# Last groups cut to the rows that exist, and the second layer's softmax chain one unit later

## What was changed

Three parts.

- First layer, last group: all operations on edges (logits, softmax steps, spread, products, message, scan, ELU) take the 392 edges that exist, not 512. Copies of the layer's output rows keep their width.
- FFN, last group: three tiles of 128 rows (384 rows, of which 272 are new) in place of four; router, hidden layer, GELU, row units, turns and stores shrink with it. In the preparation the positions of the last rows are loaded by two transfers in place of one.
- Second layer: in each body `logits` on PE comes after unit 2 (was 1) and `back` after unit 6 (was 5); on DVE the logit columns come at unit 2 (were ahead of unit 0), maximum at 3 (was 2), sum at 5 (was 4), and the copy of columns before the rows of unit 7 (was after those of 6); on ACT the exponentials at 5 (was 4), and weighing before the copy of the decay (was after it).

```diff
@@ constants
+LAST_E = E - (E // GE) * GE
+LAST_T = -(-(N - (NG - 1) * GE) // P)
+def edges_in(g):
+    return LAST_E if isinstance(g, int) and g == EG - 1 else GE
+def tiles_in(g):
+    return LAST_T if isinstance(g, int) and g == NG - 1 else TG
@@ preparation, sync engine
-            sp.dma_start(s["pnode"][:, (NG - 1) * TG:NG * TG],
-                         d["node_pos"][N - GE:N, :].rearrange("(t p) o -> p (t o)", p=P), allow_slow_non_contiguous=True).then_inc(s_pn, 16)
+            sp.dma_start(s["pnode"][:, (NG - 1) * TG:(NG - 1) * TG + LAST_T],
+                         d["node_pos"][N - LAST_T * P:N, :].rearrange("(t p) o -> p (t o)", p=P),
+                         allow_slow_non_contiguous=True).then_inc(s_pn, 16)
+            sp.dma_start(s["pnode"][:, (NG - 1) * TG + LAST_T:NG * TG],
+                         d["node_pos"][N - GE:N - LAST_T * P, :].rearrange("(t p) o -> p (t o)", p=P),
+                         allow_slow_non_contiguous=True).then_inc(s_pn, 16)
...
-            sp.wait_ge(s_pn, 32)
+            sp.wait_ge(s_pn, 48)
@@ first layer (the same cut on ACT and DVE)
             def products(g, w, m, part):
...
+                n = edges_in(g)
                 for kk in (range(0, 3), range(3, KC))[part]:
-                    mm = passes(H[m % 2][:], lambda i: s["w1s"][:, i, kk, m * P:(m + 1) * P],
-                                lambda i: xt[:, w, i, kk, :], kk == 0, kk == KC - 1)
+                    mm = passes(H[m % 2][:, 0:n], lambda i: s["w1s"][:, i, kk, m * P:(m + 1) * P],
+                                lambda i: xt[:, w, i, kk, 0:n], kk == 0, kk == KC - 1)
@@ second layer, ACT
-                    if chain and u == 4:
+                    if chain and u == 5:
                         exps(g + 2)
                     if chain and u == 7:
+                        weigh(g + 2, w)
                         decay_copy(g + 2, w)
-                        weigh(g + 2, w)
@@ second layer, DVE
             def body(g, w, nxt, chain):
-                if chain:
-                    logit_columns(g + 2, w)
                 for u in range(8):
+                    if chain and u == 2:
+                        logit_columns(g + 2, w)
                     if nxt and 2 <= u <= KC + 1:
                         low(g + 1, 1 - w, u - 2)
                     if nxt and 1 <= u <= KC:
                         scan_chunk(g + 1, 1 - w, u - 1)
+                    if chain and u == 7:
+                        columns(g + 2, w)
                     unit_rows(g, w, u)
                     if chain:
-                        if u == 2:
+                        if u == 3:
                             softmax_max(g + 2, w)
-                        if u == 4:
+                        if u == 5:
                             softmax_sum(g + 2)
-                        if u == 6:
-                            columns(g + 2, w)
                         if u == 7:
                             reciprocals(g + 2, w)
@@ second layer, PE
                     unit(g, w, u)
                     if nxt and u < KC:
                         turn(g + 1, 1 - w, u)
-                    if chain and u == 1:
+                    if chain and u == 2:
                         logits(g + 2, w)
-                    if chain and u == 5:
+                    if chain and u == 6:
                         back(g + 2)
@@ FFN (the same cut in router, gelu, scale, hidden_high and hidden_low)
             def rows_of(g, t):
             if isinstance(g, int) and g == NG - 1:
-                return bass.ds(N - GE + t * P, P)
+                return bass.ds(N - LAST_T * P + t * P if t < LAST_T else N - GE, P)
...
-                for t in range(TG):
+                for t in range(tiles_in(g)):
                     sp.wait_ge(row_out, 8 * g + 2 * t + 2)
...
-                for u in range(8):
+                for u in range(2 * tiles_in(g)):
                     unit(g, u, range(FC - 1, FC) if u < 3 else range(FC))
-                    if not last and u < 5:
+                    if not last and 3 + u < 2 * tiles_in(g + 1):
                         turn(g + 1, 3 + u)
```

More of the change, by code:

```diff
@@ L941, in logit_copy @@
                 wait(act, ab_ex, 2 * G)
-                act.activation(logit, LG[0:HEADS, :], ACT.Copy).then_inc(e_out, 1)
+                act.activation(logit[:, 0:edges_in(G)], LG[0:HEADS, 0:edges_in(G)], ACT.Copy).then_inc(e_out, 1)
             def exps(G):
                 act.wait_ge(shifted, G + 1)
-                act.activation(expo[:], expo[:], ACT.Exp).then_inc(exp_done, 1)
+                act.activation(expo[:, :, 0:edges_in(G)], expo[:, :, 0:edges_in(G)], ACT.Exp).then_inc(exp_done, 1)
             def ab_copy(g, w):
@@ L950, in ab_copy @@
                 act.wait_ge(ab_ex, 2 * g + 1)
-                act.activation(ab[:, w, 0, :], EX[:], ACT.Copy).then_inc(ab_out, 1)
+                act.activation(ab[:, w, 0, 0:edges_in(g)], EX[:, 0:edges_in(g)], ACT.Copy).then_inc(ab_out, 1)
                 act.wait_ge(ab_ex, 2 * g + 2)
-                act.activation(ab[:, w, 1, :], LG[:], ACT.Copy).then_inc(ab_out, 1)
+                act.activation(ab[:, w, 1, 0:edges_in(g)], LG[:, 0:edges_in(g)], ACT.Copy).then_inc(ab_out, 1)
             def elu(g, m):
@@ L958, in elu @@
                 wait(act, tail_done, c - 2)
-                act.activation(g1[:, m % 3, :], agg[:, m, :], ACT.Relu, bias=negb[:, m:m + 1], scale=-1.0).then_inc(neg_done, 1)
+                n = edges_in(g)
+                act.activation(g1[:, m % 3, 0:n], agg[:, m, 0:n], ACT.Relu, bias=negb[:, m:m + 1], scale=-1.0).then_inc(neg_done, 1)
                 act.wait_ge(neg_done, c + 1)
-                act.activation(g1[:, m % 3, :], g1[:, m % 3, :], ACT.Exp, scale=-1.0).then_inc(elu_done, 1)
+                act.activation(g1[:, m % 3, 0:n], g1[:, m % 3, 0:n], ACT.Exp, scale=-1.0).then_inc(elu_done, 1)
             def rows_copy(g, m):
@@ L1056, in softmax_max @@
             def softmax_max(G, W):
+                n = edges_in(G)
+                logits, shifts, top = expo[:, 1, 0:n], expo[:, 0, 0:n], run_max[:, 1:n + 1]
                 dve.wait_ge(mask_in, 16 * G + 16)
                 dve.wait_ge(e_out, G + 1)
-                dve.scalar_tensor_tensor(logit, logit, SLOPE, logit, ALU.mult, ALU.max).then_inc(chain_done, 1)
+                dve.scalar_tensor_tensor(logits, logits, SLOPE, logits, ALU.mult, ALU.max).then_inc(chain_done, 1)
                 dve.wait_ge(chain_done, STEPS * G + 1)
-                dve.tensor_tensor_scan(run_max[:, 1:GE + 1], mask[:], logit, run_max[:, 0:1],
-                                       ALU.min, ALU.max).then_inc(chain_done, 1)
+                dve.tensor_tensor_scan(top, mask[:, 0:n], logits, run_max[:, 0:1], ALU.min, ALU.max).then_inc(chain_done, 1)
@@ L1063, in softmax_max @@
                 dve.wait_ge(chain_done, STEPS * G + 2)
-                dve.tensor_tensor(expo[:, 1, :], logit, run_max[:, 1:GE + 1], ALU.subtract)
-                dve.tensor_tensor(expo[:, 0, :], run_max[:, 0:GE], run_max[:, 1:GE + 1], ALU.subtract).then_inc(chain_done, 1)
+                dve.tensor_tensor(logits, logits, top, ALU.subtract)
+                dve.tensor_tensor(shifts, run_max[:, 0:n], top, ALU.subtract).then_inc(chain_done, 1)
                 dve.wait_ge(chain_done, STEPS * G + 3)
-                dve.tensor_tensor(expo[:, 0, :], expo[:, 0, :], mask[:], ALU.min).then_inc(shifted, 1)
+                dve.tensor_tensor(shifts, shifts, mask[:, 0:n], ALU.min).then_inc(shifted, 1)
@@ L1068, in softmax_max @@
                 dve.tensor_copy(run_max[:, 0:1], run_max[:, GE:GE + 1]).then_inc(chain_done, 1)
             def softmax_sum(G):
+                n = edges_in(G)
                 dve.wait_ge(exp_done, G + 1)
                 dve.wait_ge(chain_done, STEPS * G + 4)
-                dve.tensor_tensor_scan(run_sum[:, 1:GE + 1], expo[:, 0, :], expo[:, 1, :], run_sum[:, 0:1],
+                dve.tensor_tensor_scan(run_sum[:, 1:n + 1], expo[:, 0, 0:n], expo[:, 1, 0:n], run_sum[:, 0:1],
                                        ALU.mult, ALU.add).then_inc(chain_done, 1)
@@ L1075, in softmax_sum @@
                 dve.wait_ge(chain_done, STEPS * G + 5)
-                dve.tensor_scalar(rcp, run_sum[:, 1:GE + 1], 1e-16, None, ALU.add)
-                dve.tensor_tensor(expo[:, 0, :], expo[:, 0, :], run_sum[:, 0:GE], ALU.mult).then_inc(chain_done, 1)
+                dve.tensor_scalar(rcp[:, 0:n], run_sum[:, 1:n + 1], 1e-16, None, ALU.add)
+                dve.tensor_tensor(expo[:, 0, 0:n], expo[:, 0, 0:n], run_sum[:, 0:n], ALU.mult).then_inc(chain_done, 1)
             def softmax_divide(G):
+                n = edges_in(G)
@@ L1080, in softmax_divide @@
                 dve.wait_ge(chain_done, STEPS * G + 6)
                 dve.tensor_copy(run_sum[:, 0:1], run_sum[:, GE:GE + 1])
-                dve.reciprocal(rcp, rcp).then_inc(rz, 1)
+                dve.reciprocal(rcp[:, 0:n], rcp[:, 0:n]).then_inc(rz, 1)
                 dve.wait_ge(rz, G + 1)
```

(46 more changed lines are left out.)

## What the kernel has to compute

```python
def gat_layer(x, W, a_src, a_dst, bias, src, dst, heads, out_c, concat):
    h = (x @ W).reshape(n, heads, out_c)
    al_s = jnp.einsum('nhc,hc->nh', h, a_src)
    al_d = jnp.einsum('nhc,hc->nh', h, a_dst)
    e = jax.nn.leaky_relu(al_s[src] + al_d[dst], NEG_SLOPE)
    m = jax.ops.segment_max(e, dst, num_segments=n)
    ex = jnp.exp(e - m[dst])
    z = jax.ops.segment_sum(ex, dst, num_segments=n)
    alpha = ex / (z[dst] + 1e-16)
    out = jax.ops.segment_sum(h[src] * alpha[:, :, None], dst, num_segments=n)
    ...
    return out + bias
...
h = elu(gat_layer(layernorm(x), W1, ..., heads=8, out_c=96, concat=True))
x = x + gat_layer(h, W2, ..., heads=1, out_c=768, concat=False)

xf = layernorm(x)                                  # FFN
topk_w, topk_idx = jax.lax.top_k(softmax(xf @ gate_w), 2)
topk_w = topk_w / jnp.sum(topk_w, axis=-1, keepdims=True)
combine = jnp.einsum('nk,nke->ne', topk_w, one_hot(topk_idx, 8))
h = gelu(jnp.einsum('nd,edh->enh', xf, w1) + b1)
x = x + jnp.einsum('ne,end->nd', combine, jnp.einsum('enh,ehd->end', h, w2) + b2)
```

## Baseline

| | us |
|---|---|
| time, median of 3 runs | 1771.89 (1766.87 to 1774.8) |
| the profiled execution, its own time | 1770.45 |
| its span | 1768.7 |
| PE busy | 1600.3 (90%) |
| DVE busy | 1084.9 (61%) |
| ACT busy | 650.7 (37%) |
| GpSimd busy | 709.3 (40%) |
| mean granted clock of TensorE | 0.938 |

### One profiled run, no edit

One profiled execution on the slowest core, in us unless ns is written; L12 is line 12 of the kernel. 1 busy time (PEld: TensorE's weight loads), 2 busy tenths in 40 slices (PEclk: granted clock), 3 DMA queues, 4 the chain that ended last, 5 costly groups with the idle time before them and its releaser, 6 DMA issues. The chain is left out here.

```text
span 1768.7 us, 25926 instructions
## 1 busy us (share of the span) xinstructions
PE 1600.3 (90%) x8452; PEld 1305.2 (74%) x8452; DVE 1084.9 (61%) x2315; ACT 650.7 (37%) x1116; POOL 709.3 (40%) x810
## 2 busy tenths in 40 slices
PE   7887679999999992889999958999999999999999
PEld 4443457777777771888889956888888888888888
DVE  4583657877777644556656525666556656655663
ACT  5452334544445441322222204234323423432341
POOL 7333378655566003341231014443443344334430
PEclk9899679999999995899999977999999999999999
DMA  9632012222222512232232142533443354345331
GB/s 273 171 95 81 2 55 68 79 72 72 72 72 74 90 49 87 73 107 81 89 116 81 54 154 55 177 126 116 148 164 107 118 173 137 108 137 181 108 108 72
DMA packets 100146, 185.59 MB, mean 105 GB/s; under 512 B 28112, under 2 KB 59138, under 8 KB 99956
## 3 DMA queue, kind: packets, MB, share of 16 engines
q1 hardware_dynamic: 78964, 105.87, 18.1%
q0 software_dynamic: 21120, 78.93, 15.7%
HBM read 121.54 MB, written 63.21 MB: 104 GB/s over the span
## 5 line engine op out<-in xcount | busy, mean ns | idle before, releaser
L2004 PE MATMUL f_p_row<-w1s,f_hs 128*128 128x384 f32 x1440 | 289.0, 340 | 0.0
L1563 PE MATMUL b_p_row<-w2s,b_xt 128*128 128x384 f32 x1440 | 280.4, 352 | 0.0
L1159 PE MATMUL a_p_h<-a_xt,w1s 128*128 128x512 f32 x1080 | 278.4, 409 | 0.0
L1563 PEld LDWEIGHTS b_p_row<-w2s,b_xt 128*128 128x128 f32 x1440 | 264.1, 199 | 6.9 <-issue 6.5
L1988 PE MATMUL f_p_h<-f_xt,w1s 128*128 128x512 f32 x1080 | 267.1, 398 | 0.0
L2004 PEld LDWEIGHTS f_p_row<-w1s,f_hs 128*128 128x128 f32 x1440 | 254.2, 188 | 0.4 <-DVE f_hs L1895 0.3
L1159 PEld LDWEIGHTS a_p_h<-a_xt,w1s 128*128 128x128 f32 x1080 | 203.8, 195 | 42.9 <-issue 2.2
L1988 PEld LDWEIGHTS f_p_h<-f_xt,w1s 128*128 128x128 f32 x1080 | 200.7, 189 | 46.4 <-issue 0.3
L1714 POOL DMA_INDIRECT wraw<-layer,f_stage x80 | 86.3, 1078 | 225.5 <-PE f_p_t L1952 223.0
L1839 DVE TENSOR_TENSOR f_xt<-f_p_t,f_xt 128x384 fp32r<-128x384 f32 x160 | 88.4, 553 | 114.8 <-ACT f_xt L1752 114.5
L1726 POOL TENSOR_TENSOR f_x<-f_x,wraw 128x768 f32<-128x768 f32 x76 | 138.8, 1838 | 22.1 <-DMA f_x<-in_x_dram 21.5
(11 more groups left out here) (309 smaller groups left out, 2643.0 us busy)
## 6 DMA issues: line engine op xcount, KB each, us to landing
f_x<-in_x_dram SPq DMA_DIRECT2D x80, 384.0 KB, 5.5
out_dram<-f_res SPq DMA_DIRECT2D x80, 384.0 KB, 5.8
layer<-b_rows SPq DMA_DIRECT2D x40, 384.0 KB, 2.3
layer<-a_rows SPq DMA_DIRECT2D x50, 256.0 KB, 3.0
layer<-a_rows SPq DMA_DIRECT2D x10, 260.0 KB, 2.9
o_key<-in_dst_dram SPq DMA_DIRECT2D x1, 2500.0 KB, 15.4
o_both<-in_L_gnn_W_dram SPq DMA_DIRECT2D x6, 384.0 KB, 6.2
wraw<-in_L_gnn_W_dram SPq DMA_DIRECT2D x8, 288.0 KB, 35.3
```

The costliest lines, as they stand in the source:

```text
L1159: mm = pe.matmul(out, lhs(x), rhs(y), start=start and i == 0, stop=stop and i == 2, skip_group_check=True)
L1563: mm = pe.matmul(ROW[u % 4][:, 0:HALF], xt[:, w, x, kk, t * P:(t + 1) * P], w2s[:, y, kk, h * HALF:(h + 1) * HALF], start=kk == 0 and i == ...
L2004: mm = pe.matmul(ROW[u % 3][:, 0:HALF], hs[:, x, m, t * P:(t + 1) * P], s["f2"][:, y, m, cols], start=False, stop=m == FC - 1 and i == 2, ...
```

## Forecast, written ahead of the run

PE was taken to bound all three changed stages, by its waits and matmul time. Second layer -14.5, FFN -7.9 and first layer -4 summed to -26 us from 1771.9, giving 1746; predicted 1747 us, range 1738 to 1758.

## Measured

Change in run time: -1.6%.

| | before | after |
|---|---|---|
| time, median (lowest to highest), us | 1772.95 (1766.87 to 1774.8) | 1741.36 (1736.57 to 1750.76) |
| span of the profiled execution | 1768.7 | 1737.8 |
| mean granted clock of TensorE | 0.938 | 0.941 |

The ratio of the times is 0.9839, with a 95% interval from 0.9812 to 0.9866: 28.5 us, and 31.6 us by the medians of four runs each. The forecast was 1747 us.

The account below looks back on a forecast made before the run.

Parts of the forecast that it names:

- the first two terms: Second layer: -15 - 5.5 + 3 + 3 = -14.5 us; FFN: smaller last group, -7.9 us.
- The waits for the logits: Second layer, PE waiting for gathered rows: about 15 of 17.2 us gone; the first wait, longer than 3.6, keeps some.
- The longer wait of the return transposes: Second layer: chain moves 3.59 us, PE's place only 3.24; 0.35 us more in each of eight groups, 3 us lost.
- The clock: Second layer: four slow units behind logits waits return 5.5 us in all; perhaps 2 to 4 us lost behind longer stops.
- The first layer's last group: First layer: 54 products and 18 logit matmuls at 392 columns save 3.7 us, spreads 0.4 us: -4 us.
- The FFN's last group: FFN: 66 hidden and router matmuls 3.7 us, two row units 3.5 us, two half turns 0.7 us: -7.9 us.
- The step from 512 to 392 and 384 columns: Last groups: each matmul shorter by 0.052 us at 392 columns (first layer) and 0.056 us in the FFN.
- The slower case: Second layer: longer stop before return transposes halves the clock for two units per group; 54 us lost, 1800 us; slower 0.02.

## Looking back

### Why the prediction was right

The prediction was 1747 us with a range of 1738 to 1758; the time is 1741.4. **The main cause of the 28 to 32 us is that PE no longer stands for the gathered rows in the second layer.** These waits fell from 17.2 to 4.2 us. With the second layer's part alone, all groups at full width, the kernel took 1757.5 us against 1771.5 (14.0 us, ratio 0.991); with only the logits and their columns moved by one unit, and the rest of the chain in its old place, it took 1753.4 and 1751.6 us in two measurements (ratio 0.988). The smaller last groups bring the rest, 12.6 us alone (ratio 0.993), so that the two parts are nearly of one size. 0.991 x 0.993 is the 0.984 of the whole: within their intervals, about 0.003 each way, the parts add up.

The forecast had -14.5 us for the second layer, -7.9 for the FFN and -4 for the first layer. By the means of all traces that have a part and of those that do not, the stretches fell by 13.6, 8.2 and 6.1 us. So the first two terms were right in size, and the third, which was a mistake in counting, makes up most of what the sum is short.

- *The waits for the logits, forecast 15 us of 17.2.* 13.0 went: six waits of 17.2 us became one of 4.2. That one is the first, which was 5.90. PE came to it 3.6 us later in its stage, as forecast, but the rows landed 5.9 us after the last of their gathers was issued, where it had been 4.0, so that only 1.7 us came off. The forecast had these rows land when they did before. In all later groups the rows were there.
- *The longer wait of the return transposes, forecast 3 us lost.* Most of them waited 0.46 us before and 0.9 us after, 4.7 us in eight groups before and 7.7 after: 3.0 us, for the reason given, that no turn stands in front of them at their new place. With maximum, sum and exponentials left at their old units this wait was zero in all eight groups, the stage took 334.1 us and the kernel 1746.0, ratio 0.986 without any cut of the last groups. Moving the middle of the chain was thus not needed. Whether it costs measurable time is less sure: the intervals of the variants (0.984 to 0.989 without that move, 0.988 to 0.994 with it) still touch.
- *The clock, forecast 5.5 us back behind the logits and 2 to 4 lost behind the return transposes, net 2.5 gained.* In the first pair of traces the stage fell by 20.2 us; waits make 10.0 of them (13.0 - 3.0), and 10.2 us are row units and transposes that ran faster, nearly all by the clock. Behind the waits for the logits five slow units (the forecast had four) had lost 7.8 us and one lost 2.2 after, so 5.6 us came back, as forecast. Behind the return transposes this pair shows a gain where the forecast had a loss: three runs of 54 matmuls took 12.3, 11.2 and 11.2 us against 9.66 before, and two of 36 took 7.8 and 8.1 against 6.5 after. But that is chance: the same program of the second layer took 338.9 us at a granted clock of 0.94 in one trace and 348.2 at 0.91 in another, with 11.6 us lost behind the return transposes. By the means of three traces and two, the stage fell by 13.6 us, of which waits make 9.9, and 3.7 us are left for the clock and all the rest. The forecast of 2.5 is within what five traces can tell. Both levels are seen, 1.00 (2.4 GHz) for whole stretches and 0.50 (1.2 GHz) from 660 to 700 us, where PE mostly waits; a stop of 0.9 us was followed by slow units in five of seven places in the slower of these two traces and in one of seven in the other, and where the stops were gone, in none of eight. The Trainium skill, "TensorE: Matmul & The Clock Gate", section "What's actually happening", has the same order of cause: throttled is the default, and activity releases it. The traces agree in the bodies of the second layer's groups, where the slow units stand behind stops; in the first layer there are slow stretches behind no stop, told below.
- *The first layer's last group, forecast 4 us.* It gave 5.0 us in the first pair of traces, 5.6 with that cut alone, and 6.1 by the means of three traces with the narrow group and five with the wide one. Two errors of the sum met here, and that they partly cancelled is luck. The group has 108 products of 512 columns (six chunks, six parts of the depth, three passes), where the sum had 54; at 0.051 us each this makes 7.1 us with logits and spreads. And the clock took 1.5 us of that back, in one block of 18 products that ran 5.0 us for 3.46, and in the first pair 0.8 us more in the last tails.
- *The FFN's last group, forecast 7.9 us.* Router 2.78 to 2.10 us, hidden layer 13.75 to 10.58, row units to the end 17.88 to 14.49, row units of the group before with two turns fewer 16.01 to 15.29: 8.0 us. Of the other 1.4 us of that stretch 1.1 lie at its start, where the clock rose earlier in the first router's matmuls, and are not the change's.
- *The step from 512 to 392 and 384 columns, forecast 0.052 and 0.056 us a matmul.* Measured 0.051 (18 in 4.37 and in 3.46 us) and 0.060 (27 in 6.57 and in 4.96 us). The Trainium skill, "TensorE: Matmul & The Clock Gate", section "Back-to-back issue gap", gives for an isolated matmul a gap that grows by one column per 2.4 GHz cycle, by which 120 and 128 columns are 0.050 and 0.053 us, an estimate from the page; the traces agree for the first and show a little more for the second. For a stream in which every matmul has a weight load of its own, as here, the same section of the Trainium skill has about 131 ns at 512 columns; the traces do not bear that out, with 234 ns (18 products start to start in 4.21 us).
- *The slower case, 1800 us, the clock down for two units in every group.* The mechanism exists, the price was too high: where it struck most, in six of eight groups, the pairs of units took 7.9 to 9.4 us for 6.5 and not 13, which sums to 12 us and not 54.

### What to carry to other kernels

When an engine waits for a transfer whose start is fixed by the same loop, move the consumer alone, as late as the chain behind it allows, and find out which of the later steps have to follow. Here maximum, exponentials and sum did not have to: left early, they were ready when PE asked. A moved step changes its distance to its neighbours by what stands between them at the new place: count the turns and transposes there, and check the number of matmuls in a term against the count in the profile (1080 in ten groups is 108 in one). A stop of PE costs its length and at times 1 to 3 us more in clock, which scatters from execution to execution. One pair of traces put 20.2 us on the second layer where five traces say 13.6 and the times of that part alone 14 to 16, so such a change is judged by several runs of each part.

### What the runs showed of the hardware that was not expected

- The share of slow places behind the return transposes grows with the stop in front of them. Over the eight traces, in groups three to ten: behind no stop none of nine was slow, behind 0.3 to 0.5 us 4 of 26, behind 0.8 to 1.2 us 14 of 25, and behind 1.4 to 2.0 us 4 of 4. A slow place lost 1.3 to 2.9 us. One of the places in the kernel before:

```profile
912.41 0.38 PE L1539 MATMUL b_p_lg<-ident,b_expo 1*128 1x1 f32 x4 [1.06 <-DVE b_run_sum L1438]
...
914.40 12.30 PE L1563 MATMUL b_p_row<-w2s,b_xt 128*128 128x384 f32 x54
```

- Slow stretches stand behind no stop as well. In the first layer they follow the spreads (8 rows, `a_p_ex` and `a_p_lg`) and the matmuls of 2 columns, in seven of the nine groups ahead of the last, in all eight traces. In the kernel before, for one of them:

```profile
449.51 1.12 PE L1175 MATMUL a_p_ex<-a_expo,headmap 8*128 8x512 f32 x2
450.47 1.02 PE L1176 MATMUL a_p_lg<-a_expo,headmap 8*128 8x512 f32 x2
451.42 1.05 PE L1195 MATMUL a_p_as<-v,a_g 128*128 128x2 f32 x8
452.33 0.85 PE L1200 MATMUL a_p_ro<-ident,a_g 128*128 128x128 f32 x4
452.98 1.49 PE L1152 MATMUL a_p_t<-ident,raw 128*128 128x128 f32 x6
454.12 3.21 PE L1159 MATMUL a_p_h<-a_xt,w1s 128*128 128x512 f32 x9
457.17 0.82 PE L1152 MATMUL a_p_t<-ident,raw 128*128 128x128 f32 x6
457.74 2.32 PE L1159 MATMUL a_p_h<-a_xt,w1s 128*128 128x512 f32 x9
```

The last group had none there in the five traces with 512 columns, and one slow block (5.01, 4.99 and 4.99 us for 18 products, against 3.46) in all three with 392. So the narrow group is not the exception; what spared the wide last group was not tried.
- One program showed the granted clock of the second layer at 0.91 and at 0.94 in two traces, and 9 us of difference with it.
- The eight gathers of the second layer's third group landed 4.0 us after the last was issued in the three traces in which DVE asks for them ahead of unit 0, and 5.6 to 5.9 us in the five in which it asks at unit 2, with the same start relative to the stage. DVE in the kernel before, then after:

```profile
722.95 0.16 DVE L1412 TENSOR_TENSOR b_lsum<-raw,b_dlog 128x4 f32<-128x4 f32 x1 [12.09 <-DMA raw<-layer,b_stage]
```

```profile
723.19 0.16 DVE L1438 TENSOR_TENSOR b_lsum<-raw,b_dlog 128x4 f32<-128x4 f32 x1 [7.17 <-DMA raw<-layer,b_stage]
```

In the later groups the landing takes 4.0 to 6.5 us in either kind of kernel. Whether it is the work that goes on meanwhile (the row unit and its store) that slows those of the third group was not tried.
